# RWKV phase reordered over the engines, and attention whose leading product rows are loaded head by head

### Which function is being tuned?

```python
x = L0_attn_x                                   # 2 x 2048 x 256, f32
x = x + layernorm(rwkv(layernorm(x)))           # time mix with the WKV recurrence, then channel mix
x = x + layernorm(ffn(layernorm(x)))
# in ffn: h = ln1(x); 16 heads of 16 channels
scores = einsum('bqhd,bkhd->bhqk', q, k) / sqrt(16)
ctx = einsum('bhqk,bkhd->bqhd', softmax(scores), v)
# then x + ctx @ Wo, a router over 8 experts (top 2), the experts, and their weighted sum
# in rwkv: channel mix is sigmoid(xr @ Wr) * (square(relu(xk @ Wk)) @ Wv)
```

### What was edited?

First phase: the square of the hidden layer goes from GpSimd (eight pieces) to ScalarE (one instruction), the sum `X1` from GpSimd to VectorE; TensorE turns `n3` before the gate product of the channel mix and no longer between `turn_n1` and the q products; first and last steps have orders of their own. Banks of N1T and N3T are exchanged. Attention: the leading rows of k and q are loaded head by head, 32 partitions in each transfer, q broadcast from one part; two semaphores guard the heads 0, 1 and 2, 3, and a third the remaining products; `turn` moves behind the scores of the fourth head.

```diff
-        KV, R2, V, ATT, N1T, N2T, N3T = 0, 4, 0, 6, 6, 2, 0
+        KV, R2, V, ATT, N1T, N2T, N3T = 0, 4, 0, 6, 0, 2, 6
 # GpSimd
-                    squares(i, range(0, 3))
-                        pool.tensor_tensor(X1[:], x2[:], xres[:], ALU.add).then_inc(S("X1"), 1)
 # VectorE, steady step
-                        mix2(i)
-                    normalise("3", x2, x2, rs["3"], i - 1)
-                    wkv_scan(i + 1); normalise("0", n1, ...)
-                        v.wait_ge(S("X1"), i)
-                        stats_pair("4", X1)
+                    mix2(i, 0)
+                        wkv_scan(i + 1)
+                        norm_x2(i - 1)          # ends with X1 = x2 + xres on VectorE
+                    mix2(i, 1)
+                        stats_pair("4", X1)
+                        norm_n1(i + 2)
+                        norm_n3(i - 1)
 # VectorE, the first step
+                    stats_x(0); norm_n1(0); constants(); mix(0); stats_x(1); wkv_scan(0)
+                    norm_n1(1); mix(1); wkv_sums(0); wkv_output(0); residual(0, 0); norm_n2(0, 0)
 # ScalarE
+                    turned_n3(i - 1)            # before the sigmoid
+                    x_normed(i + 2, par)
+                    act.drain()
+                    act.activation(hid[:], hid[:], ACT.Square).then_inc(S("hid"), 1)
 # TensorE
+                    channel_mix_in(i); turn_n3(i - 1); channel_mix_gate(i); turn_n1(i + 2)
+                    if isinstance(i, int) and i == N - 1:
+                        channel_mix_out(i)
+                        qk(i - 1)
+                        values(i - 1)
+                        return
+                    qk(i - 1); values(i - 1); attention_out(i + 1); channel_mix_out(i); turn_n2(i + 1)
 # attention, load_qk
-                        for k, q in LEAD + REST:      # 16 partitions, two heads each
+                    for h in range(4):
+                        for n in range(2):
+                            r = lead(h).start + 2 * DH * n
+                            sp.dma_start(kst[r:r + 2 * DH, par, h], kq[b, g // CH, g % CH, 1, h, 0:2]).then_inc(
+                                S(f"lead_loaded{h // 2}{par}"), 16)
+                            sp.dma_start(qst[r:r + 2 * DH, par, h], kq[b, g // CH, g % CH, 0, h, n:n + 1].to_broadcast(
+                                [2, DH, T])).then_inc(S(f"lead_loaded{h // 2}{par}"), 16)
 # attention, TensorE
-                    if j == 0 and qc == 0:
-                        pe.wait_ge(S("qk_loaded"), 16 * NLOAD * (m // 4 + 1))
+                    if j % 16 == 0 and qc == 0:
+                        pe.wait_ge(S(f"lead_loaded{p}{par}"), 16 * 8 * (m // 8 + 1))
                         scores(w, kt, 0)
                         scores(w, kt, 1)
-                        if kt == TURN_KT and w + 1 < NWIN:
-                            turn(w + 1)
                         values(KT * w + kt - 1)
                         scores(w, kt, 2)
                         scores(w, kt, 3)
+                        if kt == TURN_KT and w + 1 < NWIN:
+                            turn(w + 1)
```

More of the change, by code:

```diff
@@ L209, in rstd_pair, with split @@
                     pool.tensor_tensor(nb[n][:], nb[n][:], mone[:], ALU.mult).then_inc(S("shift" + n), 1)
[L211 to L216, removed]
+                def split(i):
+                    for m in range(4):
+                        pool.wait_ge(S("part1"), 4 * i + m + 1)
+                        pool.tensor_tensor(parts[:, m // 2, m % 2, 2, :], rest[:, m], parts[:, m // 2, m % 2, 1, :],
+                                           ALU.subtract).then_inc(S("part2"), 1)
                 def step(i, par):
@@ L234, in step @@
                         rstd("3", i - 1)
[L235 to L239, removed]
-                        pool.tensor_tensor(X1[:], x2[:], xres[:], ALU.add).then_inc(S("X1"), 1)
-                    squares(i, range(0, 3))
+                    if isinstance(i, int) and i == N:
+                        split(N - 2)
                     if exists(i - 1):
                         rstd_pair("4", i - 1)
-                    squares(i, range(3, 8))
                     if exists(i + 1):
@@ L247, in step @@
                         pool.tensor_tensor(ff[:, 1], ff[:, 1], vv_[:], ALU.mult).then_inc(S("input_term"), 1)
[L248 to L252, removed]
+                    if exists(i - 1) and not (isinstance(i, int) and i == N - 1):
+                        split(i - 1)
                     if exists(i + 1):
@@ L283, in normalise, with mix2 @@
                     return ins
-                def mix2(i):
-                    wait(v, S("r2"), i)
-                    for m, name in enumerate(("cm_k", "cm_r")):
+                def mix2(i, m):
+                    if exists(i):
+                        wait(v, S("r2"), i)
                         v.wait_ge(S("mix2_tmp"), 2 * i + m + 1)
                         for d in range(CH):
-                            ins = v.scalar_tensor_tensor(mx2[:, m, d], xc[:, d, :, 1:CT + 1], col(name, d),
-                                                         mt2[:, m, d], ALU.mult, ALU.add)
+                            ins = v.scalar_tensor_tensor(mx2[:, m, d], xc[:, d, :, 1:CT + 1],
+                                                         col(("cm_k", "cm_r")[m], d), mt2[:, m, d], ALU.mult, ALU.add)
                         ins.then_inc(S("mixed2"), 1)
@@ L346, in wkv_output, with channel_mix_out, norm_x2 @@
                     v.tensor_tensor(rw[:], num[:], den[:], ALU.mult).then_inc(S("rw"), 1)
-                def step(i, par):
+                def channel_mix_out(i):
+                    v.wait_ge(S("sig"), i + 1)
+                    v.wait_ge(S("kv"), i + 1)
+                    v.tensor_tensor(x2[:], sg[:], tok(KV), ALU.mult).then_inc(S("kv_read"), 1)
+                def norm_x2(i):
+                    normalise("3", x2, x2, rs["3"], i)
+                    v.drain()
+                    v.wait_ge(S("x_res_loaded"), 32 * i + 32)
+                    wait(v, S("X1_stored"), 32 * i)
+                    wait(v, S("h1"), i)
+                    v.tensor_tensor(X1[:], x2[:], xres[:], ALU.add).then_inc(S("X1"), 1)
+                    v.drain()
@@ new lines, in norm_n1, with norm_n3, split @@
+                def norm_n1(i):
+                    wait(v, S("n1T"), i)
+                    normalise("0", n1, xin, rs["0"][:, 1, :], i).then_inc(S("n1"), 1)
+                def norm_n3(i):
+                    v.wait_ge(S("n2T"), i + 2 if exists(i + 1) else N)
+                    normalise("4", n3, X1, rs["4"][:, 1, :], i).then_inc(S("n3"), 1)
+                def split(i):
+                    for m in range(4):
+                        v.wait_ge(S("part0"), 4 * i + m + 1)
+                        v.tensor_tensor(rest[:, m], ps[:, QK[m], :], parts[:, m // 2, m % 2, 0, :],
+                                        ALU.subtract).then_inc(S("rest"), 1)
@@ new lines, in residual, with norm_n2, stats_x @@
+                def residual(i, par):
+                    v.wait_ge(S("att_out"), i + 1)
+                    v.tensor_tensor(x1[par][:], tok(ATT), h0[par][:], ALU.add).then_inc(S("x1"), 1)
+                    v.drain()
+                    stats("2", x1[par])
+                def norm_n2(i, par):
+                    if exists(i - 2):
+                        v.wait_ge(S("n3T"), i - 1)
+                    normalise("2", n2, x1[par], rs["2"], i).then_inc(S("n2"), 1)
+                def stats_x(i):
+                    v.wait_ge(S("x_loaded"), 32 * (i + 1))
+                    stats_pair("0", xin)
@@ new lines, in first, with last @@
+                def first():
+                    stats_x(0)
+                    norm_n1(0)
+                    constants()
+                    mix(0)
+                    stats_x(1)
+                    wkv_scan(0)
+                    norm_n1(1)
+                    mix(1)
+                    wkv_sums(0)
+                    wkv_output(0)
+                    residual(0, 0)
+                    norm_n2(0, 0)
+                def last():
+                    channel_mix_out(N - 1)
+                    v.wait_ge(S("x2"), N)
+                    stats("3", x2)
+                    norm_x2(N - 1)
+                    split(N - 2)
+                    stats_pair("4", X1)
+                    norm_n3(N - 1)
+                    split(N - 1)
@@ L349, in step @@
+                def step(i, par):
+                    if isinstance(i, int) and i < 0:
+                        if i == -1:
+                            first()
+                        return
+                    if isinstance(i, int) and i == N:
+                        last()
+                        return
                     if exists(i - 1):
-                        v.wait_ge(S("sig"), i)
-                        v.wait_ge(S("kv"), i)
-                        v.tensor_tensor(x2[:], sg[:], tok(KV), ALU.mult).then_inc(S("kv_read"), 1)
+                        channel_mix_out(i - 1)
@@ L353, in step @@
```

(185 more changed lines are left out.)

50 lines of the change are left out of this document (14 added, 36 removed).

### What did one profiled run look like?

How to read it: one execution, slowest core, us unless ns; L and a number is a source line. 1 busy time by engine, 2 the same in 40 slices (tenths; PEclk the granted TensorE clock), 3 DMA queues, 4 the chain that set the end, 5 groups by cost and what they waited for, 6 DMA issues and landing times. The chain is left out here.

```text
span 2976.4 us, 52988 instructions
## 1 busy us (share of the span) xinstructions
PE 2434.7 (82%) x20034; PEld 1260.8 (42%) x20035; DVE 1923.8 (65%) x2460; ACT 1680.6 (56%) x3348; POOL 524.0 (18%) x592
## 2 busy tenths in 40 slices
PE   3699998844999999999999999998570599999940
PEld 1455555520222222222222222222460499999940
DVE  5688887516898999999898999992341122222226
ACT  4465566310888888888888888887110234334410
POOL 1244343331000000000000000000005311111146
PEclk8899999975999999999999999999775799999975
DMA  2022221249203030300303030000755111111136
GB/s 85 8 64 64 78 63 57 64 103 307 33 16 59 9 62 9 56 18 22 48 16 58 9 62 9 23 9 9 201 148 189 56 36 37 35 35 37 37 95 202
DMA packets 151638, 188.00 MB, mean 63 GB/s; under 512 B 14400, under 2 KB 121920, under 8 KB 151328
## 3 DMA queue, kind: packets, MB, share of 16 engines
q1 hardware_dynamic: 139344, 150.97, 20.2%
q0 software_dynamic: 12112, 34.49, 3.4%
HBM read 111.61 MB, written 73.40 MB: 62 GB/s over the span
## 5 line engine op out<-in xcount | busy, mean ns | idle before, releaser
L908 DVE TENSOR_REDUCE part_max<-ps_scores 128x2 f32<-128x1024 f32 x1024 | 1205.2, 1221 | 172.7 <-PE ps_scores L816 146.5
L892 ACT ACTIVATE probs<-ps_scores_t 128x512 f32<-128x512 f32 x2048 | 1106.3, 595 | 213.8 <-PE ps_scores_t L833 154.5
L833 PE MATMUL ps_scores_t<-q_stack,k_stack 99*32 99x512 bf16 (+1 forms) x8192 | 636.4, 383 | 12.6 <-DMA q_stack<-neg_max_rows 6.3
L846 PE MATMUL ps_ctx<-probs,v_tiles 128*32 128x512 f32 x4096 | 537.1, 596 | 8.4 <-ACT probs L892 6.6
L816 PE MATMUL ps_scores<-k_stack,q_stack 64*128 64x512 bf16 x2048 | 376.3, 395 | 64.4 <-DMA q_stack<-scr_parts 43.1
L833 PEld LDWEIGHTS ps_scores_t<-q_stack,k_stack 99*32 99x32 bf16 (+1 forms) x8192 | 187.0, 96 | 467.4 <-ACT probs L892 285.5
L1424 ACT ACTIVATE xn<-e_xt,expert_vec 128x128 f32<-128x128 f32 x142 | 57.3, 453 | 417.7 <-PE e_xt L1376 417.7
L1386 PEld LDWEIGHTS e_up<-xn 128*128 128x128 f32 x2272 | 266.4, 193 | 6.1 <-DVE xn L1459 1.4
L1386 PE MATMUL e_up<-xn 128*128 128x128 f32 x2272 | 267.0, 276 | 2.0 <-DVE xn L1459 1.0
L816 PEld LDWEIGHTS ps_scores<-k_stack,q_stack 64*128 64x128 bf16 x2048 | 93.1, 93 | 398.9 <-issue 241.6
L1398 PE MATMUL e_down<-expert_w,xn 128*128 x1136 | 256.8, 379 | 0.0
(11 more groups left out here) (201 smaller groups left out, 2251.8 us busy)
## 6 DMA issues: line engine op xcount, KB each, us to landing
expert_w<-in_W SPq DMA_DIRECT2D x16, 1024.0 KB, 14.1
scr_parts<-qk_parts SPq DMA_DIRECT2D x16, 768.0 KB, 6.4
k_stack<-scr_parts SPq DMA_DIRECT2D x96, 128.0 KB, 10.1
q_stack<-scr_parts SPq DMA_DIRECT2D x96, 128.0 KB, 10.6
scr_x_slots<-expert_zero_row SPq DMA_DIRECT2D x1, 9088.0 KB, 38.1
xn<-scr_x_slots SPq DMA_DIRECT2D x71, 128.0 KB, 2.0
scr_y_slots<-xn POOLq DMA_DIRECT2D x71, 128.0 KB, 2.8
scr_v_aug<-v_aug SPq DMA_DIRECT2D x16, 512.0 KB, 3.5
```

The costliest lines, as they stand in the source:

```text
L833: ins = pe.matmul(psS[c:c + COLS, n % 3, :], kst[all_rows(h), par, h, kt * P + c:kt * P + c + COLS], qst[all_rows(h), par, h, QW * qc:QW * ...
L846: ins = pe.matmul(psC[32 * h:32 * h + 32, :], vt[:, kt, 32 * h:32 * h + 32], pb[kt % 2][:, h, :], start=(kt == 0), stop=(kt == KT - 1))
L892: act.activation(pb[kt % 2][:, h, :], psS[:, ring(w, kt, h) % 3, :], ACT.Exp, scale=DH ** -0.5).then_inc(S("ring_read"), 1)
L908: v.tensor_reduce(pmx[:, 2 * p:2 * p + 2, a, c], psM[:, n % 2], AX.X, ALU.max).then_inc(S("max_read"), 1)
```

### How fast was the old version?

| what | us |
|---|---|
| median of 3 runs (2973.39 to 2974.51) | 2973.83 |
| profiled execution, its own time | 2978.03 |
| its span | 2976.4 |
| PE / DVE / ACT / POOL busy over the span | 2434.7 / 1923.8 / 1680.6 / 524.0 |
| from one `attention_out` to the next in the steady chunks (334.30 to 401.90) | 67.6 |
| PE / DVE / ACT / POOL busy in 330.00 to 397.50 | 61.08 / 56.01 / 39.67 / 27.96 |
| first channel mix product starts (L564 on `mixed`, `ffn_wk`) | 95.69 |
| last `scr_parts` store of the first phase is issued | 650.45 |
| first load of attention is issued | 658.94 |
| PE busy in 738.50 to 2040.00 (1301.50 long) | 1264.34 |
| zeroing of `scr_x_slots`, 9088.0 KB: issue to landing | 38.1 |

### What was predicted before the run?

A ring through VectorE was taken to bound the first phase, TensorE the steady attention. 2973.8 - 31 (first phase) - 6 (attention's start) - 20 (steady attention) = 2917 us, 2882 to 2948 in 8 of 10 cases.

### Did it help?

The kernel now needs 1.4% more time.

The kernel became slower: 3017.19 us median (3015.73 to 3018.33) against 2974.17 us, a ratio of 1.0144 with a 95% interval of 1.0127 to 1.0162.

What follows compares the result with a forecast made beforehand.

Steps and rivals of the forecast that it cites:

- the new loads: Attention's start: splitting starts the first job some 15 us sooner, but only the queue time saved by wider transfers comes through, 6 us.
- the first phase: Phase before attention: 31 us gained, from steady chunks (15 us over six), an earlier channel mix (8) and the last step (8).
- strongest way to the other side: ScalarE's long square and X1 lengthen the ring 5 us a chunk, late maxima hold windows 1.5 us: near 2990 us; slower 0.04.
- the moved turn: Steady attention: turn behind the fourth head ends TensorE's 27.8 us of stalls; later maxima may give part back; 20 us counted.
- The early start: Attention's first job starts some 15 us sooner, but the first window waits for maxima queued behind the zeroes; 6 us counted.
- The first channel mix: First phase: chunk 1's projections ahead of chunk 0's attention_out start the channel mix 8 us sooner than 95.69.
- The last step: End of first phase: value product no longer behind chunk 6's q, k, v; 8 us gained with late square and shorter tail.
- the steady chunk: First phase, ring through VectorE: earlier n3 turn and less GpSimd disturbance gain 2.5 us a chunk, 15 us over six.
- that wait and X1: VectorE in each chunk: most of the 3.61 us wait for the rstd behind n3 goes, X1 adds about 1.2 us.
- GpSimd would disturb VectorE less: First phase chunks: with the squares gone from GpSimd, VectorE is disturbed less; no size of its own given.

### Why was the prediction wrong?

The forecast was 2917 us, faster by 57; measured were 3017 us, slower by 43. It missed by 100 us, and on the other side. The failed step is the new loads: counted as a gain of 6 us, they cost 125.

**What failed: the loads.** The change loads k and q head by head into 32 partitions at a time where it was 16 partitions of two heads. The prediction took "what the wider transfers save of the queue: 6 us" as a gain. It went by their width, 32 partitions in place of 16 at 128 KB either way, and not by the shape in which a transfer is described. The new ones read `[2, 16, 2048]`, and while they ran the DMA queue used 12.8% of the sixteen engines, as much as two of them, at 53 GB/s, where the old ones used all at 120 GB/s. This is the main cause of the measured outcome: with the old loads put back alone into the changed kernel it took 2891.95 us, 125 us less; with each transfer cut into two of 16 partitions, all else kept, 2881.4 us; and the kernel before with the new loads alone took 3095.81 us. The Trainium skill, "DMA: Bandwidth & Descriptors", section "Why a DMA increments its semaphore by 16 and not by 1", has the rule that an outermost dimension of two gives two engines; the measured 12.8% agree with it. No run separated the dimension of two from the 32 partitions written. Without the slow loads the forecast would have been too high: the kernel with 16 partitions per transfer took 2881.4 us, 36 less than 2917, since the first phase gained more than was counted.

**How slow loads became lost time.** In two ways, both by what stands behind them in the queue. At the start of attention the expert weights and the zeroes were issued some 25 us later relative to the first load, and the first window, which waits for row maxima queued behind them, started 24.9 us later. At the start of each unit the next unit's loads filled the queue for some 38 us, the maxima of the second window landed late, and TensorE waited, 6.6 us in the first unit and 14 to 15 us in six more, 95.7 us in all on the maxima, with a granted clock of 0.50 to 0.64 for about 4 us after each. With the same slow loads issued in three parts behind the maxima, the kernel took 2909.32 us and this wait was 0.4 us in all. The prediction named late maxima as its strongest way to the other side, but for another reason, the moved turn; that reason is false, since with the turn moved and the old loads TensorE waited only 0.8 us for maxima behind the first window.

**The moved turn: right.** The prediction said that `turn`, moved behind the fourth head, no longer stalls TensorE, and counted 20 of the 27.8 us of stalls. In the kernel with the old loads put back the stall was gone from every window but the first (1.0 us is left), and the time from the first to the last scores of attention fell by 29.4 us.

**The early start: right in kind.** In the changed kernel the first window came 24.9 us later, for the reason above. The forecast said that an earlier first job is mostly lost, since the first window waits for the zeroes. With transfers of 16 partitions the first job started 19 us sooner relative to the first load, and the first window under 4 us sooner; 6 had been counted.

**The first phase: right in kind, too small.** Forecast 31 us, measured 57.5. The first channel mix starts 8.5 us sooner (8 forecast). The last step gave 2.4 us, counted from chunk 7's attention_out to the first load of attention (8 forecast): its value product waits 4.8 us for the late square and the tail is hardly shorter. The term mis-sized is the steady chunk: 2.5 us forecast, 7.6 measured (from chunk 1's attention_out to chunk 7's 407.7 us before, 361.8 after). Most of it is VectorE's busy time, 56.0 us in one chunk before and 50.3 after: eight scans on two lines took 5.2 us less there (over the steady chunks their means fell from 1192 and 1332 ns to 734 and 727), the norm n3 1.4 us less (2.83 to 1.38) and a few small instructions some 0.6 us less, against 1.2 us more for X1. VectorE's idle time fell by 1.8 us only, since its wait for the rstd behind n3 went from 3.6 to 0.6 us but that for attention_out's product from 1.4 to 3.1. The prediction counted that wait and X1, but said only that GpSimd would disturb VectorE less and gave it no number, though the scans' unequal times for equal shapes stood in the trace. With GpSimd's squares left out of the kernel before, one of the two groups of scans fell from 1332 to 730 ns, the pieces of n3 from 768 to 406 ns, and the kernel became 17 us faster; a part of that is the rstd, which GpSimd reached sooner. A chunk got only 2.6 us shorter there, because TensorE then still waited 4.54 us for hT and no longer for VectorE: the shorter work of VectorE pays in full only together with the early turn of n3, which was not run alone. That the X1 addition stretched the other group of scans (1021 ns with the squares left out, 734 in the changed kernel) is read from the traces; its move was not run alone. The Trainium skill, "SBUF — State Buffer", section "Who interferes with whom", says that the one pair of ports which GpSimd shares with VectorE is an exclusive lock, and that a VectorE instruction with two SBUF inputs contends for it with a GpSimd instruction that reads SBUF. The scans, stretched from 730 to 1332 ns on average, agree in direction.

### What carries over to other kernels?

Before a transfer is reshaped, look at the outermost dimension of both sides and not only at partitions and bytes: the DMA engines' busy share while it runs says whether it is spread. Here two transfers of 16 partitions with an outermost dimension of 16 beat one of 32 partitions with one of 2. Small transfers on the critical path, as row maxima here, should be issued ahead of bulk loads that have time, or the loads cut so that they fit between them. When equal instructions of VectorE differ in length, look at what GpSimd does at that moment; moving its work away shortened instructions of VectorE that the change did not touch. And where two engines close rings of nearly the same length, as TensorE's wait for hT and VectorE's norms and scans did here, relieving one of them shows only part of its worth.

### What was not expected of the hardware?

The old loads, 128 KB each over 16 partitions and two heads, kept all engines busy (103.8%) and landed after 10 us in the median, at 120 GB/s. Transfers of one head and 64 KB on the same 16 partitions landed after 2.2 us and moved 142 GB/s with 49.7% of the engines: per byte less than half the engine time. Both read rows of 4 KB. No run tells why.

The issue of four small transfers of the maxima took 2.9 us on a free queue. Begun 5.8 us behind the 9088 KB of zeroes it took 29.97 us (the changed kernel), 11.4 us behind them 23.08 us (16 partitions per transfer), and 28.0 us behind them 6.75 us (the kernel before): in all three it ends 34 to 36 us after the zeroes were issued. The issuing queue itself is held, so its next instructions are late too.
